# Final stage of a ViT tower: eight input buffers, all loads issued at once, rows addressed by group, partition, tile and choice

**Profile.** The page is one execution under the profiler, slowest core; times in us unless marked ns, Lnnn a source line. Parts: engine busy times, 40 slices in busy tenths (PEclk is TensorE's granted clock), DMA queues, the critical chain, the costliest instruction groups (busy, mean ns, idle before and its releaser), DMA issues. The chain is left out here.

```text
span 1785.0 us, 42417 instructions
## 1 busy us (share of the span) xinstructions
PE 1271.1 (71%) x11735; PEld 1093.5 (61%) x11735; DVE 1250.5 (70%) x4433; ACT 1147.2 (64%) x4619; POOL 943.2 (53%) x1466
## 2 busy tenths in 40 slices
PE   4777767999999999999999964343431089999400
PEld 3776756777777777777877753342331078888400
DVE  4998955888888888888888867666766133333167
ACT  3575746999999999999999952111210067766300
POOL 2444424444444444444444422878787657777454
PEclk8999877999999999999999985555555589999755
DMA  4111000000000000000000020111111133333376
GB/s 154 54 42 33 1 1 9 2 2 2 2 2 2 2 2 2 2 3 2 2 2 2 2 78 31 35 38 36 35 36 48 45 86 101 101 93 96 75 176 167
DMA packets 70260, 71.53 MB, mean 40 GB/s; under 512 B 12597, under 2 KB 60810, under 8 KB 69952
## 3 DMA queue, kind: packets, MB, share of 16 engines
q1 hardware_dynamic: 46616, 41.57, 8.6%
q0 software_dynamic: 12544, 22.29, 4.2%
q10 hardware_dynamic: 10920, 5.54, 1.2%
HBM read 40.43 MB, written 29.88 MB: 39 GB/s over the span
## 5 line engine op out<-in xcount | busy, mean ns | idle before, releaser
L892 ACT ACTIVATE a_prob<-a_bs,a_nmax 128x169 f32<-128x169 f32 x1408 | 601.6, 640 | 4.1 <-DVE a_nmax L941 4.1
L892 ACT ACTIVATION_READ_ACCUMULATOR a_prob<-a_bs,a_nmax 128x1 f32 x1408 | 544.6, 446 | 0.0
L941 DVE TENSOR_REDUCE a_nmax<-a_bs 128x2 f32<-128x338 f32 (+1 forms) x640 | 317.4, 537 | 101.4 <-PE a_bs L773 98.8
L973 DVE SCALAR_TENSOR_TENSOR a_att<-a_prob,a_rcp 128x169 f32<-128x169 f32 x704 | 273.7, 446 | 0.5 <-POOL a_prob L707 0.5
L1148 POOL DMA_INDIRECT routed_rows<-r_rows,r_slot x208 | 221.7, 1066 | 72.7 <-issue 71.5
L773 PE MATMUL a_bs<-a_kf,a_qp 32*128 32x169 f32 x2048 | 218.7, 332 | 35.3 <-ACT a_prob L892 33.2
L1563 DVE COPY e_wc<-k_weights 128x512 f32 x184 | 80.2, 436 | 200.2 <-PE e_yp L1513 113.9
L902 ACT ACTIVATE a_flip<-a_bt 128x384 f32<-128x384 f32 x384 | 216.7, 742 | 4.3 <-PE a_bt L785 4.3
L1580 POOL DMA_INDIRECT expert_rows<-e_ys,e_xin x184 | 182.0, 989 | 67.9 <-issue 37.5
L773 PEld LDWEIGHTS a_bs<-a_kf,a_qp 32*128 32x128 f32 x2048 | 152.6, 187 | 85.2 <-ACT a_prob L892 59.1
L317 PE MATMUL t_yp<-t_w,t_norm 128*104 128x128 f32 x1040 | 134.3, 294 | 46.9 <-DVE t_norm L178 46.9
(11 more groups left out here) (192 smaller groups left out, 2890.0 us busy)
## 6 DMA issues: line engine op xcount, KB each, us to landing
e_xin<-routed_rows SPq DMA_DIRECT2D x184, 64.5 KB, 1.9
c_yin<-expert_rows SPq DMA_DIRECT2D x8, 1352.0 KB
t_raw_p<-in_x_dram SPq DMA_DIRECT2D x16, 338.0 KB
out_dram<-c_res ACTq DMA_DIRECT2D x8, 676.0 KB
t_raw_d<-in_x_dram SPq DMA_DIRECT2D x16, 312.0 KB
k_weights<-in_w_dram SPq DMA_DIRECT2D x1, 4096.0 KB, 12.0
routed_rows<-r_rows,r_slot POOLq DMA_INDIRECT x208, 2.4
expert_rows<-e_ys,e_xin POOLq DMA_INDIRECT x184, 2.2
```

The costliest lines, as they stand in the source:

```text
L892: ins = act.activation(prob[:, a, t, :], bank_of(n, u)[:, s * NT:(s + 1) * NT], ACT.Exp, bias=nmax[:, a, t:t + 1], accum_out=rsum[:, a, t: ...
L941: dve.tensor_reduce(nmax[:, a, slots[0]:slots[-1] + 1], bank_of(n, u)[:, 0:m * NT].rearrange("p (s n) -> p s n", n=NT), AX.X, ALU.max, neg ...
L973: ins = dve.scalar_tensor_tensor(out=att[:, t // 2, at:at + NT], in0=scaled, scalar=factor, in1=plain, op0=ALU.mult, op1=ALU.add)
```

**Old kernel.**

- time, median of 3 runs: 1787.37 us (1786.75 to 1792.23)
- profiled execution: time: 1786.85 us
- profiled execution: span: 1785.0 us
- busy VectorE (DVE), GpSimd (POOL), ScalarE (ACT): 1250.5, 943.2, 1147.2 us
- expert stage's scatters (L1580), POOL: 184, of 989 ns, from 1437.2 us on
- first load of the final stage: 1686.1 us
- DMA, mean over the span: 40 GB/s

**Reference program.**

```python
probs = softmax(xf @ W_gate)                  # xf: layernorm of h, 10816 x 128
top_g, top_i = top_k(probs, 2)
for e in range(16):
    y = y + gates[:, e, None] * (gelu(xf @ W1[e]) @ W2[e])
out = h + y                                   # 64 x 169 x 128, f32
```

**Modification.** A row of `expert_rows` is now numbered by group, partition, tile and choice, so that a group's results for one partition are one run of 13 KB; `dest` is recomputed for this at the start of the routing stage. The final stage has eight input buffers in the place that `xt` and `weights` held, issues all loads at once in two parts (96 and 8 partitions), adds in place into `hid`, and stores from there through the same queue. VectorE has eight tiles of a group; the other five are multiplied by ScalarE and added by GpSimd.

```diff
@@ routing_phase
+            dve.tensor_copy(home[:, :], dest[:, 0, :])
+            dve.tensor_scalar(leap[:, :], dest[:, 0, 0:1], float(TPG - 1), None, ALU.mult).then_inc(s_home, 1)
+            dve.wait_ge(s_home, 1)
+            for t in range(TPG):
+                ins = dve.tensor_scalar(dest[:, t, :], home[:, :], leap[:, 0:1], float(K * t), ALU.add, ALU.add)
+            ins.then_inc(s_dest, 1)
+            dve.wait_ge(s_dest, 1)
@@ combine_phase
-        yin = [sb(f"yin{u}", [TT, N, K * D]) for u in range(2)]
-        res = [sb(f"res{u}", [TT, N, D]) for u in range(2)]
-        POOLED = 4
-        yv = yd.rearrange("(t p k) d -> p t (k d)", p=TT, k=K)
+        SPLIT = (slice(0, 96), slice(96, TT))
+        POOLED = 5
+        yin = [sb(f"yin{r}", [TT, N, K * D]) for r in range(ROUNDS)]
+        yv = yd.rearrange("(g p t k) d -> p g t (k d)", p=TT, t=N, k=K)
...
-                sp.dma_start(yin[u][:, :, :], yv[:, ds(r * N, N), :]).then_inc(s_in[u], 16)
+            for r in range(ROUNDS):
+                for rows in SPLIT:
+                    sp.dma_start(yin[r][rows, :, :].rearrange("p t c -> p (t c)"),
+                                 yv[rows, r, :, :].rearrange("p t c -> p (t c)")).then_inc(s_in[r], 16)
+            for r in range(ROUNDS):
+                sp.wait_ge(s_two, NV * (r + 1))
+                sp.wait_ge(s_pool, POOL_STEPS * (r + 1))
+                for rows in SPLIT:
+                    sp.dma_start(ov[rows, r * N:(r + 1) * N, :], hid[rows, r * N:(r + 1) * N, :]).then_inc(s_out, 16)
...
+        @block.scalar
+        def _(act):
+            for r in range(ROUNDS):
+                act.wait_ge(s_in[r], WAY)
+                for t in range(NV, N):
+                    for k in range(K):
+                        part = yin[r][:, t, k * D:(k + 1) * D]
+                        ins = act.activation(part, part, ACT.Copy, scale=gates[:, r * N + t, k:k + 1])
+                ins.then_inc(s_mul, 1)
...
-                    pool.tensor_tensor(part, part, factor, ALU.mult).then_inc(s_pool, 1)
-                pool.tensor_tensor(res[u][:, NV:, :], yin[u][:, NV:, 0:D], yin[u][:, NV:, D:], ALU.add)\
-                    .then_inc(s_pool, 1)
-                pool.tensor_tensor(res[u][:, NV:, :], res[u][:, NV:, :], hid[:, ds(r * N + NV, POOLED), :], ALU.add)\
-                    .then_inc(s_pool, 1)
+                pool.wait_ge(s_mul, r + 1)
+                pool.tensor_tensor(first, first, yin[r][:, NV:, D:], ALU.add).then_inc(s_pool, 1)
+                pool.wait_ge(s_pool, POOL_STEPS * r + 1)
+                pool.tensor_tensor(rows, rows, first, ALU.add).then_inc(s_pool, 1)
```

More of the change, by code:

```diff
@@ L1027, in routing_phase @@
         dest = sb("dest", [TT, TPG, K])
+        home = sb("home", [TT, K])
+        leap = sb("leap", [TT, 1])
         tile_no = sb("tile_no", [1, MTILES])
@@ L1103, in routing_phase @@
         s_end = sem("end")
+        s_home = sem("home")
+        s_dest = sem("dest")
         s_w = sem("w")
@@ L1593, in combine_phase @@
         sb, sem = sb_of(nc, ctx, "c"), sem_of(nc, ctx, "c")
-        N = TPG
-        yin = [sb(f"yin{u}", [TT, N, K * D]) for u in range(2)]
-        res = [sb(f"res{u}", [TT, N, D]) for u in range(2)]
-        s_in = [sem("in0"), sem("in1")]
+        N = 13
+        ROUNDS = NTILES // N
+        SPLIT = (slice(0, 96), slice(96, TT))
+        WAY = 16 * len(SPLIT)
+        POOLED = 5
+        NV = N - POOLED
+        POOL_STEPS = 2
+        yin = [sb(f"yin{r}", [TT, N, K * D]) for r in range(ROUNDS)]
@@ L1598, in combine_phase @@
+        s_in = [sem(f"in{r}") for r in range(ROUNDS)]
         s_one = sem("one")
         s_two = sem("two")
+        s_mul = sem("mul")
         s_pool = sem("pool")
-        POOLED = 4
-        NV = N - POOLED
-        POOL_STEPS = 4
-        s_out = [sem("out0"), sem("out1")]
-        yv = yd.rearrange("(t p k) d -> p t (k d)", p=TT, k=K)
+        s_out = sem("out")
+        yv = yd.rearrange("(g p t k) d -> p g t (k d)", p=TT, t=N, k=K)
         ov = out.rearrange("b n d -> (b n) d").rearrange("(t p) d -> p t d", p=TT)
@@ L1607, in combine_phase @@
         block = ctx.enter_context(nc.Block())
-        ROUNDS = NTILES // N
         @block.sync
         def _(sp):
-            def load(r, i, u):
-                wait_count(sp, s_two, NV, r - 2, NV)
-                wait_count(sp, s_pool, POOL_STEPS, r - 2, POOL_STEPS)
-                sp.dma_start(yin[u][:, :, :], yv[:, ds(r * N, N), :]).then_inc(s_in[u], 16)
-            rounds(sp, ROUNDS, 2, 0, load)
+            for r in range(ROUNDS):
+                for rows in SPLIT:
+                    sp.dma_start(yin[r][rows, :, :].rearrange("p t c -> p (t c)"),
+                                 yv[rows, r, :, :].rearrange("p t c -> p (t c)")).then_inc(s_in[r], 16)
@@ L1619, in _ @@
+            for r in range(ROUNDS):
[3 more added lines that the diff above has]
+                    sp.dma_start(ov[rows, r * N:(r + 1) * N, :], hid[rows, r * N:(r + 1) * N, :]).then_inc(s_out, 16)
+            sp.wait_ge(s_out, WAY * ROUNDS)
         @block.vector
         def _(dve):
[L1621 to L1628, removed]
+            for r in range(ROUNDS):
+                dve.wait_ge(s_in[r], WAY)
@@ L1629, in body @@
                 for k, s in ((0, s_one), (1, s_two)):
                     for t in range(NV):
-                        row = hid[:, ds(r * N + t, 1), :] if k == 0 else res[u][:, t:t + 1, :]
+                        row = hid[:, r * N + t, :]
                         if k:
-                            wait_count(dve, s_one, NV, r, t + 1)
+                            dve.wait_ge(s_one, NV * r + t + 1)
                         dve.scalar_tensor_tensor(
-                            out=res[u][:, t, :], in0=yin[u][:, t, k * D:(k + 1) * D],
-                            scalar=gates[:, ds(r * N + t, 1), k], in1=row.rearrange("p o d -> p (o d)"),
+                            out=row, in0=yin[r][:, t, k * D:(k + 1) * D], scalar=gates[:, r * N + t, k:k + 1], in1=row,
@@ L1637, in body @@
                             op0=ALU.mult, op1=ALU.add).then_inc(s, 1)
-            rounds(dve, ROUNDS, 2, 0, body)
+        @block.scalar
+        def _(act):
+            for r in range(ROUNDS):
+                act.wait_ge(s_in[r], WAY)
[4 more added lines that the diff above has]
+                ins.then_inc(s_mul, 1)
@@ L1641, in _ @@
         @block.gpsimd
         def _(pool):
[L1643 to L1652, removed]
-                    pool.tensor_tensor(part, part, factor, ALU.mult).then_inc(s_pool, 1)
-                wait_count(pool, s_pool, POOL_STEPS, r, 2)
-                pool.tensor_tensor(res[u][:, NV:, :], yin[u][:, NV:, 0:D], yin[u][:, NV:, D:], ALU.add)\
-                    .then_inc(s_pool, 1)
-                wait_count(pool, s_pool, POOL_STEPS, r, 3)
-                pool.tensor_tensor(res[u][:, NV:, :], res[u][:, NV:, :], hid[:, ds(r * N + NV, POOLED), :], ALU.add)\
-                    .then_inc(s_pool, 1)
@@ L1661, in _ @@
[L1661 to L1672, removed]
+            for r in range(ROUNDS):
+                pool.wait_ge(s_mul, r + 1)
+                first = yin[r][:, NV:, 0:D]
+                rows = hid[:, r * N + NV:(r + 1) * N, :]
+                pool.tensor_tensor(first, first, yin[r][:, NV:, D:], ALU.add).then_inc(s_pool, 1)
+                pool.wait_ge(s_pool, POOL_STEPS * r + 1)
+                pool.tensor_tensor(rows, rows, first, ALU.add).then_inc(s_pool, 1)
@@ L1685, in vit_tower_kernel @@
         table = sb("table", [1, 2, MTILES], I32)
[L1686 to L1692, removed]
+        mid = ExitStack()
+        with mid:
+            xt = sb_of(nc, mid, "k")("xt", [128, TOKENS])
+            token_phase(nc, x, gamma, beta, tok_w, tok_b, edge_masks, ident, hid, xt)
+            attention_phase(nc, proj_w, k_bias, head_mask, lam, ident, xt)
+            weights = sb_of(nc, mid, "k")("weights", [128, E, 2 * F])
+            routing_phase(nc, gn, group_mean, out_w, out_b, gate_w, (iota_e, region, dest, tile_no), prefix,
+                          w12, ident, hid, xt, gates, table, weights, xd)
+            expert_phase(nc, weights, ident, table, xd, yd)
         combine_phase(nc, hid, gates, yd, out)
```

**Effect.** Run time went down by 1.2%.

| | before | after |
|---|---|---|
| time, median of 4 runs | 1789.8 us (1786.75 to 1792.46) | 1769.86 us (1768.52 to 1771.5) |
| ratio, 95% interval | | 0.9882 (0.9861 to 0.9902) |
| profiled execution: span | 1785.0 us | 1767.3 us |
| first load of the final stage issued | 1686.1 us | 1690.0 us |
| final stage, first load issued to end of span | 98.9 us | 77.3 us |

The account below looks back on a forecast made before the run. Old final stage bound by its two-buffer ring and short transfers, afterwards by VectorE: first load 8, eight rounds 54, last store 6 give 68 us for 98.9, about 30 saved, less 1.5 at routing; 1759 us, between 1748 and 1773.

Parts of the forecast that it names:

- A stage of a ring and of transfers in short pieces: Final stage before, 98.9 us: bound by load, work and store of two buffers in turn, and 1 KB and 512 B transfers.
- All eight loads take about 32 us, by the weights' rate: Final stage after: 1352 KB a round lands in about 4 us, all eight in about 32 us, less than the work.
- What is left on the path is VectorE, 6.8 us a round: Final stage after: VectorE's 16 rows take 4.3 us a round, GpSimd's two additions hold it up about 2.4 us.
- the 54 us forecast for VectorE with GpSimd's hold-ups: Final stage after: eight rounds of 6.8 us each, VectorE's own work plus the time GpSimd's additions hold it up.
- First load about 8 us, last store 6 us: Ends of the final stage: first load about 8 us, 11.7 us before; last store the 6 us of the final stretch.
- Head operations 1.5 us: Head of the routing stage, on its path: some fifteen small VectorE operations give back about 1.5 us.
- The rival, scattered rows 13 KB apart slowing the experts: Expert stage: 0.18 us more per each of 184 tiles loses 33 us, time 1792 us; chance of slower 0.04.

**Why the prediction was right in the time and wrong in the bound.**

Predicted were 1759 us, 28 us saved, from a stage of 68 us; measured were 1769.9 us, 20 us saved, from a stage of 77.3 us. Direction and range held; one term of the sum did not. That the time still fell into the range, which was 25 us wide, is partly luck: the term that failed made the stage only 9 us longer, because with fast loads the arithmetic holds the stage at 69.5 us anyway.

- **"A stage of a ring and of transfers in short pieces": half right.** Before, VectorE's round took up to 8.5 us, and it waited 43.6 us for loads and stores, 26.6 us of them up to the first load and 17.0 us behind it. But the ring was not the single cause: with a ring of two loads put back into the changed kernel, the stage takes 80.0 us against 77.3 us. Of the short pieces, runs of 1 KB put back made it 83.8 us in one profile, and the kernel's median time stayed the same.
- **"All eight loads take about 32 us, by the weights' rate": wrong, the mis-sized term.** They took 56.7 us. The weights go to 128 partitions in one transfer, 4096 KB in 12.0 us; the loads of the change go to 96 and 8 partitions, at 208 GB/s while almost nothing else moves. It is not the memory read: from the program's input the last load landed after 56.5 us. It is how a transfer lies on partitions and engines: the same bytes sent to 128 partitions in one transfer (a kernel for its time only, since its sums are of other data) landed within 28.8 us at 404 GB/s, the stage took 69.5 us and the kernel 1757.65 us, what had been predicted for the change (68 and 1759 us). Divided into 96 and 32 partitions, a packet of the same size went from 406 to 722 ns.
- **"What is left on the path is VectorE, 6.8 us a round": wrong for the change, right without the slow loads.** In six of eight rounds VectorE took 4.3 to 4.7 us and then waited for a load; the DMA engines were busy for 0.93 of the stage. Only in the last two rounds, where data lay ready, did it take 7.5 us a round beside GpSimd. With the loads on 128 partitions the two engines' work took 58.4 us, near the 54 us forecast for VectorE with GpSimd's hold-ups. That nearness is partly chance: VectorE was not held up there (33.7 us for its 128 operations); GpSimd waited for it and did most of its work afterwards.
- **"First load about 8 us, last store 6 us": 9.7 and 10.3 us**, the first because loads are slow, the last because stores were queued.
- **"Head operations 1.5 us": 2.1 us.**
- **The rival, scattered rows 13 KB apart slowing the experts: not seen.** From the first to the last scatter it was 239.9 us before, 242.0 us after, 239.5 us with loads on 128 partitions, which scatters to the same new rows, and 242.9 us with the old numbering put back.

The main cause of the measured gain is that two limits of the final stage, each at about 86 us, were moved together. One is the transfers: with the split into 96 and 8 partitions alone taken out of the change, the DMA engines were at 0.813 of sixteen, which is 13/16, and the stage took 86.1 us. The other is the arithmetic: with the old division of the work between the engines alone put back, VectorE and GpSimd needed 70.8 us from the first load on, and the stage took 85.7 us. With both moved it took 77.3 us. The DMA engines move the same 16.62 MB in about the same busy time (67 us before, 72 us after, counted on sixteen engines), but they are busy for 0.93 of the stage and not for 0.68.

One part alone therefore brings little: the split put into the kernel before gave a ratio of 1.0018 (0.9992 to 1.0045), and VectorE was then at work for 8.5 of the 9.5 us of each late round. Sums in place put into the kernel before gave 1.0 (0.9986 to 1.0014): the wait passed from stores to loads.

The other 13 us, from 98.9 us down to these limits, probably are waits of loads, arithmetic and stores for each other (VectorE alone waited 17.0 us after the first load); that is argued, and no single part is shown to remove them. Of the stage's 77.3 us, all loads at once are worth 2.7 us, the long runs about 6 us (from a profile that was the longest of five, and not seen in the time). The costs of taking parts out add up to more than the gain, so they are no shares of it. Each stage length comes from one profile; in the time, taking out the split cost 4.6 us and the new division 4.2 us. The sums in place were not taken out of the change, and neither the new division alone nor pairs of parts were tried in the kernel before.

**What to carry to other kernels.**

Take the rate of a load from a row with the same partitions and the same division into transfers, and not only with long runs: 128 partitions in one transfer moved 404 GB/s where 96 and 8 moved 208 GB/s. In a stage where transfers, arithmetic and stores are of like length, removing one wait can move it to the next, so a part that brings nothing alone may still be needed; measure the busy share of the DMA engines before and after. And compare stages by their own length, when the stages ahead spread by more than the effect.

**What the runs showed of the hardware that had not been expected.**

- VectorE's additions with two inputs from SBUF, issued one behind the other, kept a single GpSimd addition of 640 columns from ending for 31.97 us, against 1.53 us undisturbed, while in the last two rounds of the changed kernel GpSimd's additions took 1.5 to 1.6 us and VectorE was the one that slowed (7.5 us a round in place of 4.3 us). The Trainium skill ("SBUF — State Buffer", "Summary: rules for kernel authors") says that when VectorE has two SBUF inputs and the GpSimd instruction reads SBUF, the second to issue blocks until the first finishes; here the wait went on over nearly all of VectorE's 128 instructions. What decides which of the two gives way, these runs do not settle.
- Issuing sixteen loads of 13 KB runs took the queue 6 us; with 1 KB runs it took 52.5 us, and the stores behind them in the queue started 35.5 us later, counted from the first load's issue.
- With 104 partitions in one transfer the DMA share stayed at 0.813, which is 13/16.
